# Differential attention block: first score pair of the next query tile issued ahead of the last value product, and the first weight and activation loads split

## The chip, the cores and the metric

One Trainium2 chip, program on 8 of its cores. Each core works alone on one of the 8 batch elements, and nothing is exchanged between them. The metric is the device time of the slowest core in microseconds (us). TensorE does the matrix products, ScalarE the exponentials, VectorE the remaining elementwise work, GpSimd and SyncE issue DMA transfers.

## The reference

Each batch element x has S = 2048 tokens of D = 2048 values; there are 16 heads of 128 dimensions. Per head there are two score matrices, and the value product uses their weighted difference:

```python
q1 = _heads(x @ q1_w.T, B, S)          # likewise k1, q2, k2, v
attn1 = softmax(einsum('bhqd,bhkd->bhqk', q1, k1) / scale)
attn2 = softmax(einsum('bhqd,bhkd->bhqk', q2, k2) / scale)
out = einsum('bhqk,bhkd->bhqd', attn1 - lam * attn2, v)
x = _layernorm(x + out.transpose(0, 2, 1, 3).reshape(B, S, D) @ o_w.T)
q, in_scale = per_token_quant_int8(x)
acc = einsum('bsk,nk->bsn', q, weight)                       # int8 weight
x = _layernorm(x + (acc * in_scale * w_scale[:, 0] + bias).astype(float16))
```

## The kernel before, in words

The program has three blocks, one after the other. Block one is projections and attention for all heads, block two the output projection, the first layer norm, the quantisation and the transposes, block three the second product and layer norm. The change touches block one only, and the host code that packs the weights.

**Loads at the start.** GpSimd issues them, all on one software queue that also turns f32 into bf16: head 0's weights into the first half of `wq` (L155, semaphore sWQ), then the transposed activations `xTb` in four pieces of four 128-row chunks (L158, semaphores sXT to sXT4). Then, behind a wait for the first weights, come head 1's weights (L166), and then the copying of the later blocks' weights through the staging tile `stg` (L176, each transfer behind a wait for the one before). SyncE writes what was staged back to memory (L187). Heads 2 and later load their weights when the head two before has finished its projections. TensorE begins only when all four pieces of `xTb` and head 0's weights have landed.

**A head.** It has a projection part: 16 products of 128 columns for v (L219), then 16 products of 512 columns for q1, k1, q2 and k2 (L231), each a sum over 16 chunks. PSUM tiles `psA` and `psB` take turns, and VectorE copies each result out. `wslice(m, c)` picks the weights of projection m, chunk c; the host packs q1, k1, q2, k2, v in the order 0 to 4. Then comes the attention part, four query tiles (qt, 512 queries each), each over 16 key chunks c. The program calls one such pass a group; there are 64 (16 heads by 4).

**A group's work, one chunk.** `s_issue(qt, c)` makes two score products (L249) into `psA` for an even c and `psB` for an odd one. ScalarE turns the 128x1024 scores into exponentials `pb` (L285). `pv_issue(c)` waits for that and makes four products: two into `pO` (L263, with v and v2 = -lambda v) and two into `pS` (L267, with ones, the row sums). TensorE's order is written out by hand: s(0), s(1), pv(0), s(2), pv(1), ..., s(15), pv(14), pv(15), then the next group's s(0), s(1), pv(0). After pv(15) ScalarE copies `pO` to `oc` (L293) and VectorE copies `pS` to `sc_`, and pv(0) of the next group waits for both copies (semaphores sOC2 and sOC) as well as for its own exponential. ScalarE's program order is: exponential 15, the copy of `pO`, the next group's exponential 0. VectorE does the divisions two groups later.

**Semaphores.** `sS` counts finished score products, and the table `sS_after` tells ScalarE at which count the scores of a (group, chunk) are there. `sEXP` counts exponentials, `sPVD` finished value chunks.

Of the kernel before, what the change touches and what calls it, by code (L numbers as in the profile page):

```python
# [19 lines left out]
NC_ = 16  # L20
NT = 16
QT = 4
# [49 lines left out]
def build_program():  # L72
    nc = bass.Bass("TRN2", target_bir_lowering=False)

    xT_d = nc.dram_tensor("xT", [D, S], F32, kind="ExternalInput").ap()
    x_d = nc.dram_tensor("x", [S, D], F32, kind="ExternalInput").ap()
    wqkv_d = nc.dram_tensor("wqkv", [H, 128, 5 * 16 * 128], F32, kind="ExternalInput").ap()
# [11 lines left out]
    with ExitStack() as top:  # L89
# [16 lines left out]
        with nc.Block() as blk0:  # L106
            @blk0.gpsimd
            def _(g):
                g.memset(ones_sb[:], 1.0)
                g.memset(id_sb[:], 0.0).then_inc(sID, 1)  # L110
                g.wait_ge(sID, 1)
                g.affine_select(
                    out=id_sb[:], in_=id_sb[:],
                    compare_op=OP.not_equal, fill=1.0,
                    base=0, pattern=[[-1, 128]], channel_multiplier=1,
                )

        with ExitStack() as phb:
            Eb = phb.enter_context
            xT_sb = Eb(nc.sbuf_tensor("xTb", [128, NC_ * S], BF16))  # L120
            wq_sb = Eb(nc.sbuf_tensor("wq", [128, 2 * 5 * 16 * 128], BF16))
# [23 lines left out]
            sS_after = {}  # L145
            _cnt = 0
            for _grp in range(H * QT):
                for _c in range(NC_):
                    _cnt += 2
                    sS_after[(_grp, _c)] = _cnt  # L150

            @blk.gpsimd
            def _(g):
                g.wait_ge(sWQ, 0)
                g.dma_start(out=wq_sb[:, 0:10240], in_=wqkv_d[0]).then_inc(sWQ, 16)  # L155
                xtsem = [sXT, sXT2, sXT3, sXT4]
                for qq in range(4):
                    g.dma_start(  # L158
                        out=xT_sb[:].rearrange("p (c t) -> p c t", c=NC_)[:, qq * 4:(qq + 1) * 4, :],
                        in_=xT_d.rearrange("(c p) t -> p c t", p=128)[:, qq * 4:(qq + 1) * 4, :],  # L160
                    ).then_inc(xtsem[qq], 16)
                for h in range(1, H):
                    if h >= 2:
                        g.wait_ge(sPM, (h - 1) * 32)
                    g.wait_ge(sWQ, 16 * h)
                    g.dma_start(out=wq_sb[:, (h % 2) * 10240:(h % 2) * 10240 + 10240],  # L166
                                in_=wqkv_d[h]).then_inc(sWQ, 16)
                    if h == 1:
                        for i in range(2 * NC_):
                            src_ap = (wo_d[(i % NC_) * 128:(i % NC_) * 128 + 128, :]  # L170
                                      if i < NC_ else
                                      wffn_d[(i % NC_) * 128:(i % NC_) * 128 + 128, :])
                            g.wait_ge(sCV, 16 * i)
                            if i >= 2:
                                g.wait_ge(sCS, 16 * (i - 1))
                            g.dma_start(  # L176
                                out=stg_sb[:, (i % 2) * D:(i % 2) * D + D], in_=src_ap
                            ).then_inc(sCV, 16)
# [19 lines left out]
            @blk.tensor  # L198
            def _(te):
                for _s in (sXT, sXT2, sXT3, sXT4):  # L200
                    te.wait_ge(_s, 16)
                for h in range(H):
                    te.wait_ge(sWQ, 16 * (h + 1))
                    if h > 0:
                        te.wait_ge(sEXP, 64 * h)

                    def wslice(m, c):
                        base = (h % 2) * 10240 + (m * 16 + c) * 128
                        return wq_sb[:, base:base + 128]

                    def pdval(g):
                        return g + 1 if g < 16 else g + 2

                    g = 0
                    for tt in range(NT):
                        if h > 0 or g >= 2:
                            te.wait_ge(sPD, h * 33 + pdval(g - 2))
                        for c in range(NC_):
                            mm = te.matmul(  # L219
                                projb[g % 2][:, 0:128],  # L220
                                xT_sb[:, c * S + tt * 128: c * S + tt * 128 + 128],
                                wslice(4, c),
                                start=(c == 0), stop=(c == NC_ - 1),
                            )
                        mm.then_inc(sPM, 1)
                        g += 1
                    for m, _dst in enumerate((q1_sb, k1_sb, q2_sb, k2_sb)):
                        for qt in range(QT):
                            te.wait_ge(sPD, h * 33 + pdval(g - 2))
                            for c in range(NC_):  # L230
                                mm = te.matmul(  # L231
                                    projb[g % 2][:, 0:512],
                                    wslice(m, c),
                                    xT_sb[:, c * S + qt * 512: c * S + qt * 512 + 512],
                                    start=(c == 0), stop=(c == NC_ - 1),
                                )
                            mm.then_inc(sPM, 1)
                            g += 1

                    te.wait_ge(sPD, h * 33 + 33)  # L240
                    for qt in range(QT):
                        grp = h * QT + qt

                        def s_issue(qt_, c):
                            s = (h * QT + qt_) * NC_ + c
                            if s >= 2:
                                te.wait_ge(sEXP, s - 1)
                            for j, (kk, qq) in enumerate(((k1_sb, q1_sb), (k2_sb, q2_sb))):
                                te.matmul(  # L249
                                    sbank[c % 2][:, j * 512:(j + 1) * 512],  # L250
                                    kk[:, c * 128:(c + 1) * 128],
                                    qq[:, qt_ * 512:(qt_ + 1) * 512],
                                    start=True, stop=True,
                                ).then_inc(sS, 1)

                        def pv_issue(cc):
                            te.wait_ge(sEXP, grp * NC_ + cc + 1)
                            if cc == 0 and grp > 0:
                                te.wait_ge(sOC, grp)
                                te.wait_ge(sOC2, grp)  # L260
                            for j, vv in enumerate((v_sb, v2_sb)):
                                pslc = pb_sb[:, (cc % 2) * 1024 + j * 512:(cc % 2) * 1024 + (j + 1) * 512]
                                te.matmul(pO[:, j * 512:(j + 1) * 512], vv[:, cc * 128:(cc + 1) * 128],  # L263
                                          pslc, start=(cc == 0), stop=(cc == NC_ - 1))
                            for j in range(2):
                                pslc = pb_sb[:, (cc % 2) * 1024 + j * 512:(cc % 2) * 1024 + (j + 1) * 512]
                                mm = te.matmul(pS[:, j * 512:(j + 1) * 512], ones_sb[:], pslc,  # L267
                                               start=(cc == 0), stop=(cc == NC_ - 1))
                            mm.then_inc(sPVD, 1)

                        for c in range(NC_):
                            s_issue(qt, c)
                            if c >= 1:
                                pv_issue(c - 1)
                        pv_issue(NC_ - 1)

            @blk.scalar
# [481 lines left out]
```

## Time and profile before

| | |
|---|---|
| median of 2 timed runs | 3433.67 us (3430.9 and 3436.43) |
| the profiled execution, own time | 3430.78 us |
| its span, slowest core (core 1) | 3429.2 us |
| spans of the 8 cores | 3418.0 to 3429.2 us |
| TensorE busy | 3040.7 us, 89% of the span |
| VectorE and ScalarE busy | 1279.4 and 1269.0 us, 37% each |
| mean granted TensorE clock | 0.972 of full speed |

The page of the profile shows one execution on its slowest core. Lines such as L263 are lines of the kernel before. PE is TensorE, PEld its weight loads, ACT is ScalarE, DVE VectorE, POOL GpSimd, SP SyncE. "Idle before" is the time an engine stood still just ahead of an instruction, and what follows the arrow is the event that ended it. A matmul is pipelined: one of 512 columns is listed with 0.38 us, but the next can start 0.216 us after it. A clock of 1.00 is 2.4 GHz and 0.50 is 1.2 GHz; a number between them is a mean over a stretch that has both. The execution took 1.6 us more than its span, which is what lies around the program's first and last instruction.

### The profile page before, as it was taken

The page shows a single profiled execution, that of the slowest core. Times are in us where ns is not written, and L with a number is a line of the kernel's source. Part 1 is how long each engine was busy: PE and PEld are TensorE (multiplying, and loading weights), DVE is VectorE, ACT ScalarE, POOL GpSimd, SP SyncE. Part 2 cuts the span into 40 slices and gives each one's busy share as a digit, 9 for nine tenths or more (in the row PEclk, how much of TensorE's full clock was granted, in tenths as well). Part 3 has the DMA queues.
Part 4 walks back from the last instruction along what each step waited for, and adds up shares of the span by engine and source line. Part 5 has one row for each costly group of instructions (what it writes and reads, how often), then busy time and mean ns, then how long its engine had stood idle before and what let it go on. Part 6 is the DMA issues. An engine that isn't in the chain of part 4 may idle for free. (4 is left out here: it accounts for less than half of the span.)

```text
span 3429.2 us, 45202 instructions; the slowest of 8 cores (3418.0 to 3429.2 us)
## 1 busy us (share of the span) xinstructions
PE 3040.7 (89%) x16640; PEld 1380.5 (40%) x16640; DVE 1279.4 (37%) x1521; ACT 1269.0 (37%) x1283; POOL 37.8 (1%) x75
## 2 busy tenths in 40 slices
PE   1999999999999999999999999999999948884897
PEld 1444444443434343434343434343535313431343
DVE  0122423333333333333333332423232335774476
ACT  0161625252534343434434343435252522331222
POOL 0000000000000000000000000000000000000000
PEclk9999999999999999999999999999999969996898
DMA  9665010101010101020101010101000033443333
GB/s 159 142 184 134 6 33 6 33 6 33 5 33 5 34 4 34 4 34 4 34 4 35 4 34 4 35 4 35 3 5 3 5 111 106 123 122 116 110 117 111
DMA packets 98756, 172.80 MB, mean 50 GB/s; under 512 B 73712, under 2 KB 73712, under 8 KB 92144
## 3 DMA queue, kind: packets, MB, share of 16 engines
q0 software_dynamic: 11328, 75.50, 11.7%
q1 hardware_dynamic: 85200, 91.92, 8.4%
q8 instruction: 141, 2.31, 0.3%
q10 hardware_dynamic: 2016, 2.49, 0.2%
q14 instruction: 71, 0.58, 0.1%
HBM read 174.07 MB, written 50.33 MB: 65 GB/s over the span
## 5 line engine op out<-in xcount | busy, mean ns | idle before, releaser
L285 ACT ACTIVATE pb<-psA 128x1024 bf16<-128x1024 f32 x512 | 524.5, 1025 | 1301.2 <-PE psA L249 1301.2
L267 PE MATMUL pS<-pb,ones 128*128 128x512 bf16 x2048 | 611.0, 380 | 0.0
L285 ACT ACTIVATE pb<-psB 128x1024 bf16<-128x1024 f32 x512 | 524.5, 1024 | 135.1 <-PE psB L249 135.1
L263 PE MATMUL pO<-pb,vv 128*128 128x512 bf16 x1024 | 386.8, 378 | 127.9 <-ACT pb L285 116.3
L231 PE MATMUL psA<-xTb,wq 128*128 128x512 bf16 x2048 | 462.9, 379 | 0.1
L231 PE MATMUL psB<-xTb,wq 128*128 128x512 bf16 x2048 | 462.9, 379 | 0.0
L43 DVE RECIPROCAL r<-sc_ 128x512 f32<-128x512 f32 x128 | 429.2, 3353 | 13.6 <-DVE r L43 0.5
L43 DVE COPY sc_<-pS 128x1024 f32<-128x1024 f32 x64 | 78.4, 1225 | 927.2 <-PE pS L267 927.2
L263 PE MATMUL pO<-pb,v 128*128 128x512 bf16 x1024 | 388.0, 379 | 0.0
L249 PE MATMUL psA<-q,k 128*128 128x512 bf16 x1024 | 306.8, 381 | 17.9 <-DVE k L43 17.9
L263 PEld LDWEIGHTS pO<-pb,vv 128*128 128x128 bf16 x1024 | 98.3, 96 | 517.2 <-issue 508.9
L249 PE MATMUL psB<-q,k 128*128 128x512 bf16 x1024 | 304.9, 379 | 0.0
L231 PEld LDWEIGHTS psB<-xTb,wq 128*128 128x128 bf16 x2048 | 200.4, 98 | 241.6
L267 PEld LDWEIGHTS pS<-pb,ones 128*128 128x128 bf16 x2048 | 197.5, 96 | 246.1 <-issue 3.6
L231 PEld LDWEIGHTS psA<-xTb,wq 128*128 128x128 bf16 x2048 | 199.7, 98 | 238.1 <-issue 0.2
L219 PE MATMUL psA<-wq,xTb 128*128 128x128 bf16 x2048 | 136.5, 220 | 75.7 <-DMA xTb<-xT 72.3
L471 PE MATMUL pattnL<-woS,ocol 128*128 128x512 bf16 x512 | 129.3, 396 | 79.5 <-DMA ocol<-osc 66.5
L660 PE MATMUL pffnA<-wfsb,qT 128*128 128x512 bf16 x512 | 127.7, 409 | 37.6 <-DMA wfsb<-wfb 37.6
L249 PEld LDWEIGHTS psA<-q,k 128*128 128x128 bf16 x1024 | 99.2, 98 | 144.1 <-issue 27.7
L219 PEld LDWEIGHTS psA<-wq,xTb 128*128 128x128 bf16 x2048 | 121.2, 98 | 81.5 <-issue 78.0
L249 PEld LDWEIGHTS psB<-q,k 128*128 128x128 bf16 x1024 | 100.1, 98 | 122.3 <-issue 1.9
L219 PE MATMUL psB<-wq,xTb 128*128 128x128 bf16 x2048 | 136.1, 220 | 2.7 <-issue 2.6
(74 smaller groups left out, 1734.5 us busy)
## 6 DMA issues: line engine op xcount, KB each, us to landing
wq<-wqkv POOLq DMA_DIRECT2D x16, 2560.0 KB, 19.1
xin<-x SPq DMA_DIRECT2D x16, 1024.0 KB, 5.5
out<-oo SPq DMA_DIRECT2D x16, 1024.0 KB, 4.7
xTb<-xT POOLq DMA_DIRECT2D x4, 2048.0 KB, 49.1
stg<-wo POOLq DMA_DIRECT2D x16, 512.0 KB, 6.7
wob<-stg SPq DMA_DIRECT2D x16, 512.0 KB, 2.9
stg<-wffn POOLq DMA_DIRECT2D x16, 512.0 KB, 4.2
wfb<-stg SPq DMA_DIRECT2D x16, 512.0 KB, 2.7
```

The lines of the kernel that those rows point to most:

```text
L43: inst = f(*a, **k)
L219: mm = te.matmul(projb[g % 2][:, 0:128], xT_sb[:, c * S + tt * 128: c * S + tt * 128 + 128], wslice(4, c), start=(c == 0), stop=(c == NC_ ...
L231: mm = te.matmul(projb[g % 2][:, 0:512], wslice(m, c), xT_sb[:, c * S + qt * 512: c * S + qt * 512 + 512], start=(c == 0), stop=(c == NC_ ...
L249: te.matmul(sbank[c % 2][:, j * 512:(j + 1) * 512], kk[:, c * 128:(c + 1) * 128], qq[:, qt_ * 512:(qt_ + 1) * 512], start=True, stop=True, ...
L263: te.matmul(pO[:, j * 512:(j + 1) * 512], vv[:, cc * 128:(cc + 1) * 128], pslc, start=(cc == 0), stop=(cc == NC_ - 1))
L267: mm = te.matmul(pS[:, j * 512:(j + 1) * 512], ones_sb[:], pslc, start=(cc == 0), stop=(cc == NC_ - 1))
L285: sc.activation(pb_sb[:, (c % 2) * 1024:(c % 2) * 1024 + 1024], sbank[c % 2][:], AF.Exp, scale=INV_SQRT_HD,).then_inc(sEXP, 1)
L471: mm = te.matmul(path[half][:, (nt - half * 2) * 512:(nt - half * 2) * 512 + 512], ocol_sb[:, (tt % 2) * 2048 + c * 128:(tt % 2) * 2048 + ...
L660: mm = te.matmul(pffn[tt % 2][:, nt * 512:(nt + 1) * 512], qT_sb[:, c * S + tt * 128: c * S + tt * 128 + 128], wf_sb[:, c * D + nt * 512: ...
```

## The change

Three edits, all in block one.

1. TensorE's order at the three query tile borders inside a head: the next tile's s(0) is issued between pv(14) and pv(15), where it had followed pv(15). The border from one head to the next stays as it was. The loop that fills `sS_after` is rewritten in the same way; since the score products keep their order among themselves, its numbers come out as before.
2. Loads: head 0's weights come in two pieces, 4096 of the 10240 columns first, with the other 6144 behind two of the four activation pieces and behind a wait for the first piece. One more landing is counted on sWQ, so the waits on it grow by 16.
3. The host packs v first (index 0), and then q1, k1, q2, k2 (1 to 4). TensorE's indices follow.

```diff
             for _grp in range(H * QT):
+                _qt = _grp % QT
                 for _c in range(NC_):
-                    _cnt += 2
-                    sS_after[(_grp, _c)] = _cnt
+                    if _qt == 0 or _c >= 1:
+                        _cnt += 2
+                        sS_after[(_grp, _c)] = _cnt
+                    if _qt < QT - 1 and _c == NC_ - 1:
+                        _cnt += 2
+                        sS_after[(_grp + 1, 0)] = _cnt
...
-                g.wait_ge(sWQ, 0)
-                g.dma_start(out=wq_sb[:, 0:10240], in_=wqkv_d[0]).then_inc(sWQ, 16)
                 xtsem = [sXT, sXT2, sXT3, sXT4]
...
+                g.dma_start(out=wq_sb[:, 0:4096], in_=wqkv_d[0, :, 0:4096]).then_inc(sWQ, 16)
+                g.dma_start(out=xtv[:, 0:4, :], in_=xdv[:, 0:4, :]).then_inc(sXT, 16)
+                g.dma_start(out=xtv[:, 4:8, :], in_=xdv[:, 4:8, :]).then_inc(sXT2, 16)
+                g.wait_ge(sWQ, 16)
+                g.dma_start(out=wq_sb[:, 4096:10240], in_=wqkv_d[0, :, 4096:10240]).then_inc(sWQ, 16)
+                g.dma_start(out=xtv[:, 8:12, :], in_=xdv[:, 8:12, :]).then_inc(sXT3, 16)
+                g.dma_start(out=xtv[:, 12:16, :], in_=xdv[:, 12:16, :]).then_inc(sXT4, 16)
                 for h in range(1, H):
                     if h >= 2:
                         g.wait_ge(sPM, (h - 1) * 32)
-                    g.wait_ge(sWQ, 16 * h)
+                    g.wait_ge(sWQ, 16 * (h + 1))
...
                 for h in range(H):
-                    te.wait_ge(sWQ, 16 * (h + 1))
+                    te.wait_ge(sWQ, 16 * (h + 2))
...
-                                wslice(4, c),
+                                wslice(0, c),
...
-                                    wslice(m, c),
+                                    wslice(m + 1, c),
...
                         for c in range(NC_):
-                            s_issue(qt, c)
+                            if qt == 0 or c >= 1:
+                                s_issue(qt, c)
                             if c >= 1:
                                 pv_issue(c - 1)
+                            if qt < QT - 1 and c == NC_ - 1:
+                                s_issue(qt + 1, 0)
                         pv_issue(NC_ - 1)
```

On TensorE, at the border from the first to the second query tile of head 0, the kernel before has this order (`psA<-q,k` and `psB<-q,k` are score products, `pO<-pb` and `pS<-pb` value products and row sums):

```order
L249 MATMUL psB<-q,k 128x512 [waits sEXP]
L249 MATMUL psB<-q,k 128x512
L263 MATMUL pO<-pb,vv 128x512 [waits sEXP]
L263 MATMUL pO<-pb,v 128x512
L267 MATMUL pS<-pb,ones 128x512 x2
L263 MATMUL pO<-pb,vv 128x512 [waits sEXP]
L263 MATMUL pO<-pb,v 128x512
L267 MATMUL pS<-pb,ones 128x512 x2
L249 MATMUL psA<-q,k 128x512 [waits sEXP]
L249 MATMUL psA<-q,k 128x512
L249 MATMUL psB<-q,k 128x512 [waits sEXP]
L263 MATMUL pO<-pb,vv 128x512 [waits sEXP,sOC,sOC2]
```

```order
L256 MATMUL psB<-q,k 128x512 [waits sEXP]
L256 MATMUL psB<-q,k 128x512
L270 MATMUL pO<-pb,vv 128x512 [waits sEXP]
L270 MATMUL pO<-pb,v 128x512
L274 MATMUL pS<-pb,ones 128x512 x2
L256 MATMUL psA<-q,k 128x512 [waits sEXP]
L256 MATMUL psA<-q,k 128x512
L270 MATMUL pO<-pb,vv 128x512 [waits sEXP]
L270 MATMUL pO<-pb,v 128x512
L274 MATMUL pS<-pb,ones 128x512 x2
L256 MATMUL psB<-q,k 128x512 [waits sEXP]
L270 MATMUL pO<-pb,vv 128x512 [waits sEXP,sOC,sOC2]
```

The second list is the changed kernel at the same place, where the lines have other numbers (L256, L270 and L274 for L249, L263 and L267). The psA score pair has moved from behind the last value chunk to ahead of it; its wait, for an exponential of the closing group, is already met by the value chunk before it. On GpSimd, in the start of block one, the difference between the two is this (- before, + changed):

```order
-L155 DMA wq<-wqkv 128x10240
-L158 DMA xTb<-xT 128x4x2048 x4
-L166 DMA wq<-wqkv 128x10240
...
+L162 DMA wq<-wqkv 128x4096
+L163 DMA xTb<-xT 128x4x2048
+L164 DMA xTb<-xT 128x4x2048
+L166 DMA wq<-wqkv 128x6144
+L167 DMA xTb<-xT 128x4x2048
+L168 DMA xTb<-xT 128x4x2048
+L173 DMA wq<-wqkv 128x10240
```

The same bytes are issued in six transfers that had been issued in five, and head 1's weights stay behind all of them. ScalarE's and VectorE's instructions keep their order.

## Rows read from the trace of the kernel before

**Rows 1.** The page, parts 1 and 2 (busy time; 40 slices of the span).
```profile
PE 3040.7 (89%) x16640; PEld 1380.5 (40%) x16640; DVE 1279.4 (37%) x1521; ACT 1269.0 (37%) x1283; POOL 37.8 (1%) x75
...
PE   1999999999999999999999999999999948884897
PEclk9999999999999999999999999999999969996898
```

**Rows 2.** Waits of TensorE, whole span (us in total, times, longest us).
```profile
PE pO L263 <- ACT pb L285: 116.3, 136, 2.1
PE psA L219 <- DMA xTb<-xT: 72.3, 1, 72.3
```

**Rows 3.** Timeline of the border between two query tiles, core 1, 674 to 680 us.
```profile
675.03 1.02 ACT L285 ACTIVATE pb<-psB 128x1024 bf16<-128x1024 f32 x1 [0.27 <-PE psB L249]
...
675.34 0.59 PE L267 MATMUL pS<-pb,ones 128*128 128x512 bf16 x2
...
676.20 0.38 PE L263 MATMUL pO<-pb,vv 128*128 128x512 bf16 x1 [0.27 <-ACT pb L285]
...
676.63 0.59 PE L267 MATMUL pS<-pb,ones 128*128 128x512 bf16 x2
...
677.06 0.59 PE L249 MATMUL psA<-q,k 128*128 128x512 bf16 x2
...
677.37 1.01 ACT L293 COPY oc<-pO 128x1024 f32<-128x1024 f32 x1 [1.31 <-PE pS L267]
...
677.49 0.59 PE L249 MATMUL psB<-q,k 128*128 128x512 bf16 x2
678.28 1.03 ACT L285 ACTIVATE pb<-psA 128x1024 bf16<-128x1024 f32 x1
...
679.66 0.38 PE L263 MATMUL pO<-pb,vv 128*128 128x512 bf16 x1 [1.58 <-ACT pb L285]
```

**Rows 4.** Timeline, TensorE, start of head 5's attention part (no low clock behind it).
```profile
653.36 0.59 PE L249 MATMUL psA<-q,k 128*128 128x512 bf16 x2 [1.12 <-DVE k L43]
...
655.48 0.38 PE L263 MATMUL pO<-pb,vv 128*128 128x512 bf16 x1 [1.10 <-ACT pb L285]
```

**Rows 5.** Windows at the starts of the 15 later attention parts, core 1 (PEclk is third from the end).
```profile
821.00:829.00 8.00, 6.74 (x30) 2.58 (x30) 7.69 (x4) 5.10 (x6) 0.12 (x1) 1.00 0.86 147
989.00:997.00 8.00, 6.78 (x23) 2.50 (x24) 7.69 (x4) 3.99 (x4) 0.10 (x1) 0.79 0.90 148
```

**Rows 6.** Windows over the rest of the attention part, 15 heads, first and last (same columns).
```profile
328.00:409.00 81.00, 74.85 (x326) 28.14 (x325) 30.02 (x18) 57.84 (x58) 0.00 (x0) 1.00 0.12 23
...
2683.00:2763.00 80.00, 73.67 (x321) 27.68 (x320) 30.02 (x18) 57.11 (x57) 0.00 (x0) 1.00 0.02 5
```

**Rows 7.** Timeline, TensorE, first value product of the program, core 1.
```profile
151.00 0.38 PE L263 MATMUL pO<-pb,vv 128*128 128x512 bf16 x1 [2.12 <-ACT pb L285]
```

**Rows 8.** Windows 148 to 156 us, core 1, then core 6 (TensorE alone: busy, PEclk, DMA).
```profile
148.00:156.00 8.00, 5.88 (x20) 0.79 0.73 165
...
148.00:156.00 8.00, 7.12 (x32) 1.00 0.74 197
```

**Rows 9.** Timeline, head 7 from its first value product, with a low clock behind it.
```profile
991.22 0.38 PE L263 MATMUL pO<-pb,vv 128*128 128x512 bf16 x1 [1.10 <-ACT pb L285]
...
1014.80 1.01 ACT L293 COPY oc<-pO 128x1024 f32<-128x1024 f32 x1 [1.31 <-PE pS L267]
```

**Rows 10.** Timeline, GpSimd's DMA issues at the start.
```profile
2.75 0.66 POOL L155 DMA_DIRECT2D wq<-wqkv  x1 [0.86 <-POOLq L106]
3.41 3.00 POOL L158 DMA_DIRECT2D xTb<-xT  x4
23.23 0.55 POOL L166 DMA_DIRECT2D wq<-wqkv  x1 [16.82 <-DMA wq<-wqkv]
```

**Rows 11.** Windows 0 to 23 and 23 to 72 us, all engines (last two: DMA share, GB/s).
```profile
0.00:23.00 23.00, 0.00 (x0) 0.00 (x0) 0.20 (x1) 0.00 (x0) 4.49 (x12) 1.00 0.81 127
23.00:72.00 49.00, 0.00 (x0) 0.00 (x0) 0.00 (x0) 0.00 (x0) 1.09 (x2) 1.00 1.04 172
```

More of the change, by code:

```diff
@@ L147, in build_program @@
             for _grp in range(H * QT):
+                _qt = _grp % QT
                 for _c in range(NC_):
-                    _cnt += 2
-                    sS_after[(_grp, _c)] = _cnt
+                    if _qt == 0 or _c >= 1:
[4 more added lines that the diff above has]
+                        sS_after[(_grp + 1, 0)] = _cnt
             @blk.gpsimd
             def _(g):
-                g.wait_ge(sWQ, 0)
-                g.dma_start(out=wq_sb[:, 0:10240], in_=wqkv_d[0]).then_inc(sWQ, 16)
                 xtsem = [sXT, sXT2, sXT3, sXT4]
[L157 to L161, printed above, removed]
+                xtv = xT_sb[:].rearrange("p (c t) -> p c t", c=NC_)
+                xdv = xT_d.rearrange("(c p) t -> p c t", p=128)
+                g.dma_start(out=wq_sb[:, 0:4096], in_=wqkv_d[0, :, 0:4096]).then_inc(sWQ, 16)
[5 more added lines that the diff above has]
+                g.dma_start(out=xtv[:, 12:16, :], in_=xdv[:, 12:16, :]).then_inc(sXT4, 16)
                 for h in range(1, H):
@@ L727, in head_major @@
         return wt.reshape(16, 128, 16, 128).transpose(2, 1, 0, 3)
-    parts = [head_major(w) for w in (L0_attn_q1_w, L0_attn_k1_w, L0_attn_q2_w,
-                                     L0_attn_k2_w, L0_attn_v_w)]
+    parts = [head_major(w) for w in (L0_attn_v_w, L0_attn_q1_w, L0_attn_k1_w,
+                                     L0_attn_q2_w, L0_attn_k2_w)]
     wqkv = np.ascontiguousarray(np.stack(parts, axis=2))
```

## The prediction

> **What bounds the kernel now.** I read the page first. TensorE is busy for 3040.7 of 3429.2 us, and in 32 of the 40 slices at nine tenths or more [rows 1]. The reader is to see that a change can only win where TensorE stands still or runs at a lower clock. Next the waits of TensorE: 116.3 us in 136 pieces for exponentials, longest 2.1 us, and one wait of 72.3 us at the start, ended by the last activation piece [rows 2]. These are the places that the two edits touch. Then the timeline of one border between query tiles, and the granted clock around such borders and around the starts of the heads' attention parts.
>
> **The border, before.** There are 16 x 3 = 48 borders of the kind that the change touches. In [rows 3] pv(14)'s last pair starts at 675.34. At 0.216 us a product it leaves TensorE free at 675.34 + 2 x 0.216 = 675.77. pv(15) starts at 676.20, because its exponential ran from 675.03 to 676.05 and the release takes 0.15 us. That is a hole of 0.43 us. Then pv(15) (4 x 0.216 = 0.86), s(0) at 677.06, s(1) at 677.49, free at 677.92. The next pv(0) starts at 679.66: a hole of 1.74 us. So there are two holes, 2.17 us in all, with 1.72 us of work between them. The second hole is set by ScalarE: pv(15) ends, then the copy of pO at 677.37, then exponential 0 at 678.28, which ends at 679.31, then the release.
>
> **The border, after.** s(0), two products, 0.43 us, is put ahead of pv(15). It starts at 675.77 and leaves TensorE free at 676.20, the very time at which pv(15) is released. So pv(15) is not delayed, s(0) costs nothing there, and the first hole is gone. pv(15) ends as before. s(1) now starts at 677.06, not 677.49, and TensorE is free at 677.49. But exponential 0 gains nothing from scores that are ready earlier: on ScalarE it stands behind the copy of pO, which waits for pv(15). The copy still starts at 677.37, exponential 0 at 678.28, pv(0) at 679.66. The second hole grows by what the first lost: 679.66 - 677.49 = 2.17 us in one piece. Sum of this part at an unchanged clock: 48 x 0 = 0 us. From below: were the chain a little shorter than the holes show, nothing is gained, since ScalarE sets it. The gain is bounded at 48 x 0.43 = 20.7 us, if exponential 0 did profit. From above: were pv(15) pushed by the rounding of the two equal times, some 0.03 us, it is 1.4 us. I take 0. At the border from head to head nothing is changed.
>
> **The clock.** This is the term that is not zero. Behind some idle stretches of TensorE the granted clock falls to the lower level, and the trace has three cases around mine.
> - The start of a head's attention part has a hole of 1.12 us before s(0) (waiting for VectorE) and one of 1.10 us before pv(0), by the modelled ends. A product is listed with 0.38 us and the next could follow after 0.216, so by starts, as above, each hole is 0.16 us longer: 1.28 and 1.26 us, 2.54 us in all with 0.86 us of work between [rows 4]. Behind 4 of these 15 starts on core 1 the granted clock of the next stretch is 0.79 over 8 us, which is 3.4 us at 1.2 GHz; behind the other 11 it is 1.00 ([rows 5], one of each kind).
> - The touched borders as they are, 0.43 and 1.74 us (0.27 and 1.58 as listed) with 1.72 us of work between: 15 windows over the rest of each later head's attention part all show 1.00, so none of their 45 borders is followed by the low level ([rows 6], first and last of 15).
> - The program's first value product stands behind one hole that reads 2.12 us (2.28 by starts, 2.12 + 0.16), after a shorter hole for VectorE [rows 7]. Here the clock fell on 7 of the 8 cores; core 6 alone shows 1.00 ([rows 8], one of each).
> My new hole of 2.17 us in one piece lies between the second case (0 of 45) and the third (7 of 8), near the first (4 of 15), whose total is longer but divided. I take one in three, a little above the first case because the piece is undivided: 48 / 3 = 16 falls.
>
> **The price of a fall.** From the first value product to the copy of pO takes 677.37 - 655.48 = 21.89 us in head 5 without a fall [rows 3, 4], and 1014.80 - 991.22 = 23.58 us in head 7 with one [rows 9]. The difference is 1.69 us, as it should be for 3.4 us at half speed. In all 16 x 1.69 = 27.0 us. Ends: 0 falls, 0 us; a fall at every border, 48 x 1.69 = 81.1 us.
>
> The Trainium skill, "TensorE: Matmul & The Clock Gate", in the section "Why this matters for your kernels", asks only that idle gaps between bursts of matmuls stay under about 3 us; by it a hole of 2.17 us is harmless and this term would be 0. The rows do not agree with it as a safe limit: the clock fell behind a hole of 2.28 us and behind pairs of 1.28 and 1.26 us. The same page, in "A second HAM failure mode: psum-queue depth-cycling", says that short idle moments between groups of matmuls can be enough to make the clock go down and up again, which is what the rows show here.
>
> **The loads.** The same bytes go through the same queue: weights first, activations after. TensorE's wait is still for all four activation pieces, and now for both weight pieces, so it starts when the whole 11.0 MB (2.6 of weights, 8.4 of activations, in bf16) is there. Before, that is at 72.3 us [rows 2]. GpSimd's new wait for the first piece (1.05 MB; at the 127 GB/s of the first 23 us [rows 11] some 8 us) holds back the second weight piece and everything behind it on GpSimd's queue: two activation pieces, head 1's weights and the staging. Meanwhile two activation pieces, 4.2 MB, are queued, 24 us of work at 172 GB/s [rows 11], so the DMA engines don't run dry. Each issue takes 0.6 to 0.75 us of GpSimd [rows 10], hidden as well; without that cover the one extra issue costs 0.7 us. Head 1's weights, issued at 23.23 before, are issued after the second piece lands, at some 45 us, while two activation pieces still queue ahead; they land when they did. Bounds: if the slow first 23 us ran at the later rate, 23 x (1 - 127/172) = 6 us are gained; if the engines ran dry once, 2 us are lost. I take 0. That v's weights now come first saves nothing, since no product starts on them alone, and the new indices only name other addresses: 0 us.
>
> **Sum.** The profiled execution took 3430.8 us. 3430.8 + 0 (border) + 27.0 (clock) + 0 (loads) = 3457.8 us, call it 3458. The median of the runs shown is 3433.7, 2.9 us above the profiled one, so a measured median may stand a few us higher.
>
> **Rivals.**
> - *Nothing happens* (3431 to 3437, centre 3434). The border is a tie on both ends and the clock doesn't mind a hole of 2.17 us. For it: 0 of 45 behind the same idle total. Against it: the two cases where the clock fell behind similar holes. Chance 0.20. It is the case that the rule of the Trainium skill, "TensorE: Matmul & The Clock Gate", "Why this matters for your kernels", would have come out: no fall, 3431 from the profiled run.
> - *The moved pair pays* (3410 = 3430.8 - 20.7). It needs exponential 0 to start earlier by the 0.43 us. Against it: ScalarE's order, copy then exponential, with the copy's start fixed by pv(15) in [rows 3]. A start of TensorE before 72 us would be of this kind too, worth up to 6 us by the bound above; against that speak the waits for all pieces. Chance 0.05.
> - *A fall behind every border* (3430.8 + 81.1 = 3512, 2.4% slower). It decides if an unbroken 2.17 us is always enough, as 2.28 us (after another hole) was on 7 of 8 cores. From about 41 of 48 borders (69 / 1.69) the loss passes 2%. Against it: behind 2.54 us in two pieces the clock held 11 times of 15, and each fall delays what follows, so chances hardly repeat evenly. Chance 0.04.
> - *The forecast*, some 5 to 30 falls: 3439 to 3482. Chance 0.71.
>
> **How the numbers follow.** The likeliest case gives 3458. The range for 8 in 10 takes in the upper part of "nothing happens" and the bulk of the forecast: from 3433 to 3476, where 3476 is 27 falls. A measurement of this kernel can tell about 2%, 69 us, from no change. Faster by over that: the paying pair is worth 0.6% only, so 0.01. Slower by over that: the fall behind every border, 0.04. Within 2%: the rest, 0.95.
>
> **What would show it.** In the changed kernel's timeline of a border: pv(15) directly behind s(0) with hardly any idle, the copy of pO about 1.2 us after it, and before pv(0) an idle that reads about 2.0 us where 1.58 stood. The waits for exponentials in total stay near 116 us plus or minus 10. The windows behind the borders show clocks under 1.00 at a third of them; the time from one copy of pO to the next is 24.2 us without and 25.9 us with a fall. The first product stands at 72 us as before. I am wrong if the clock is 1.00 behind all borders (then 3434), if pv(0) comes sooner than 3.4 us after pv(15) starts (then ScalarE didn't set it), or if the first product moves by more than 3 us.

## The result, and the profile after

| | before | changed |
|---|---|---|
| median of all executions | 3432.72 us (10) | 3455.16 us (12) |
| lowest | 3430.9 us | 3450.36 us |
| ratio changed to before | | 1.0056, 95% interval 1.0045 to 1.0068 |
| profiled execution, span of the slowest core | 3429.2 us (core 1) | 3450.6 us (core 3) |
| TensorE busy in it | 3040.7 us | 3059.5 us |

The change makes the kernel 0.56% slower, some 19 us. The medians are over all executions, among them some in which the cores of one die show a lower granted clock and take longer; the ratios leave those out, so ratios are quoted from here on.

The page, parts 1 and 2, of the changed kernel answers to [rows 1]:

```profile
PE 3059.5 (89%) x16640; PEld 1388.9 (40%) x16640; DVE 1279.1 (37%) x1521; ACT 1270.1 (37%) x1283; POOL 38.4 (1%) x76
...
PE   1999999999999999999999999999999948884897
PEclk9999999999999999999999999999999979996898
```

The reader is to see how little there is to see: the same 16640 products take 18.8 us longer, the other engines take what they took to within 1.1 us (PEld, which loads TensorE's weights, takes 8.4 us more), and of the 40 digits of the clock one differs, by a tenth and outside block one. Next the waits of TensorE, which answer to [rows 2] (us in total, times, longest us):

```profile
PE pO L270 <- ACT pb L295: 122.2, 88, 2.1
PE psA L226 <- DMA xTb<-xT: 72.6, 1, 72.6
```

The wait at the start has the same length. The waits for exponentials are 88 pieces, not 136: 48 short ones are gone, one for each border, and yet their total has grown by 6 us rather than shrunk. Most of that growth is in the listing: the two holes of a border read 0.27 and 1.58 us before, the one hole reads 2.01, while by starts it is 2.17 us in both. Where the short waits went stands in the timeline of the same border as in [rows 3], here on core 3:

```profile
675.79 1.02 ACT L295 ACTIVATE pb<-psB 128x1024 bf16<-128x1024 f32 x1 [0.27 <-PE psB L256]
...
676.52 0.59 PE L256 MATMUL psA<-q,k 128*128 128x512 bf16 x2
676.96 0.38 PE L270 MATMUL pO<-pb,vv 128*128 128x512 bf16 x1
...
677.82 0.59 PE L256 MATMUL psB<-q,k 128*128 128x512 bf16 x2
678.13 1.01 ACT L303 COPY oc<-pO 128x1024 f32<-128x1024 f32 x1 [1.31 <-PE pS L274]
...
679.04 1.03 ACT L295 ACTIVATE pb<-psA 128x1024 bf16<-128x1024 f32 x1
...
680.42 0.38 PE L270 MATMUL pO<-pb,vv 128*128 128x512 bf16 x1 [2.01 <-ACT pb L295]
```

s(0) at 676.52 and pv(15) at 676.96 stand back to back (2 x 0.216 us and a hundredth apart). From pv(15) to pv(0) it is 680.42 - 676.96 = 3.46 us, exactly as before (679.66 - 676.20 in [rows 3]). The listed wait grew from 1.58 to 2.01 us.

The granted clock behind six borders in a row (windows of 6 us, each laid near the border's next value product, core 3; PEclk is third from the end):

```profile
680.00:686.00 6.00, 5.53 (x25) 2.19 (x26) 5.90 (x2) 4.06 (x5) 0.00 (x0) 1.00 0.00 0
706.00:712.00 6.00, 5.97 (x21) 2.21 (x20) 5.69 (x4) 3.08 (x3) 0.00 (x0) 0.72 0.00 0
730.00:736.00 6.00, 5.39 (x24) 2.13 (x24) 5.90 (x2) 4.22 (x5) 0.00 (x0) 1.00 0.01 3
851.00:857.00 6.00, 5.55 (x25) 2.22 (x26) 5.90 (x2) 4.03 (x5) 0.00 (x0) 1.00 0.01 3
875.00:881.00 6.00, 5.41 (x18) 2.14 (x19) 5.90 (x2) 3.20 (x4) 0.00 (x0) 0.72 0.01 3
901.00:907.00 6.00, 5.42 (x24) 2.13 (x24) 5.90 (x2) 4.19 (x5) 0.00 (x0) 1.00 0.00 0
```

0.72 over 6 us is 3.4 us at 1.2 GHz; before, no border had that [rows 6]. What one costs can be read from ScalarE's copies of pO, one a group (timeline of ScalarE, core 3):

```profile
849.10 1.01 ACT L303 COPY oc<-pO 128x1024 f32<-128x1024 f32 x1 [1.31 <-PE pS L274]
...
873.29 1.01 ACT L303 COPY oc<-pO 128x1024 f32<-128x1024 f32 x1 [1.31 <-PE pS L274]
...
899.26 1.01 ACT L303 COPY oc<-pO 128x1024 f32<-128x1024 f32 x1 [1.31 <-PE pS L274]
```

The group without a fall takes 24.19 us, the next one, with a fall, 25.97. Over all cores the periods come in two kinds, 24.19 and 24.47 us, which both kernels have, and with a fall 25.69 and 25.97. So a fall behind a border costs 1.50 us.

The stretches of 1.2 GHz in the attention part, counted in the clock records of all 8 cores (48 borders and 15 later head starts on each; "attention" is the time from the program's first value product to the start of pv(15) of the last group, mean of the cores; the fall that 7 cores have at the program's first value product before, and 4 in the changed kernel, is in neither count):

| | falls behind borders | behind later head starts | attention, mean |
|---|---|---|---|
| before | 0 of 384 | 30 of 120 | 2618.1 us |
| changed | 87 of 384 | 55 of 120 | 2638.7 us |

87 x 1.50 + 25 x 1.69 (the price in [rows 9]) = 173 us over 8 cores, 21.6 us a core; the attention part grew by 20.6, and the mean core's span by 20.3 (from 3423.4 to 3443.7). The whole loss is there. On the loads, GpSimd's issues in the changed kernel answer to [rows 10]:

```profile
2.70 0.66 POOL L162 DMA_DIRECT2D wq<-wqkv  x1 [0.80 <-POOLq L106]
...
13.53 0.55 POOL L166 DMA_DIRECT2D wq<-wqkv  x1 [8.66 <-DMA wq<-wqkv]
...
48.07 0.55 POOL L173 DMA_DIRECT2D wq<-wqkv  x1 [32.50 <-DMA wq<-wqkv]
```

The first piece landed at some 13.5 us, and head 1's weights were issued at 48, not at 23; the first product came at 72.6 us against 72.3.

### The profile page after: what moved, and what is told of

The parts are those of the page before. It is cut to its first block and busy times, and to the rows that moved or that the text cites. A ratio compares the mean times of both kernels' runs of the same rounds, so it can differ in the third digit from the quotient of the medians.

```text
span 3450.6 us, 45203 instructions; the slowest of 8 cores (3436.8 to 3450.6 us)
## 1 busy us (share of the span) xinstructions
PE 3059.5 (89%) x16640; PEld 1388.9 (40%) x16640; DVE 1279.1 (37%) x1521; ACT 1270.1 (37%) x1283; POOL 38.4 (1%) x76
## 5 line engine op out<-in xcount | busy, mean ns | idle before, releaser
L274 PE MATMUL pS<-pb,ones 128*128 128x512 bf16 x2048 | 617.7, 383 | 0.0
L270 PE MATMUL pO<-pb,vv 128*128 128x512 bf16 x1024 | 393.7, 384 | 133.3 <-ACT pb L295 122.2
L270 PE MATMUL pO<-pb,v 128*128 128x512 bf16 x1024 | 393.9, 385 | 0.0
L256 PE MATMUL psA<-q,k 128*128 128x512 bf16 x1024 | 309.4, 384 | 17.9 <-DVE k L43 17.9
L256 PE MATMUL psB<-q,k 128*128 128x512 bf16 x1024 | 309.7, 384 | 0.0
L270 PEld LDWEIGHTS pO<-pb,vv 128*128 128x128 bf16 x1024 | 99.2, 97 | 513.7 <-issue 504.9
L274 PEld LDWEIGHTS pS<-pb,ones 128*128 128x128 bf16 x2048 | 199.9, 98 | 254.3 <-issue 18.1
L226 PE MATMUL psA<-wq,xTb 128*128 128x128 bf16 x2048 | 136.8, 220 | 76.0 <-DMA xTb<-xT 72.6
L256 PEld LDWEIGHTS psA<-q,k 128*128 128x128 bf16 x1024 | 99.6, 98 | 145.3 <-issue 29.7
L256 PEld LDWEIGHTS psB<-q,k 128*128 128x128 bf16 x1024 | 101.2, 99 | 125.5 <-issue 7.6
```

The lines of the kernel that those rows point to most:

```text
L226: mm = te.matmul(projb[g % 2][:, 0:128], xT_sb[:, c * S + tt * 128: c * S + tt * 128 + 128], wslice(0, c), start=(c == 0), stop=(c == NC_ ...
L256: te.matmul(sbank[c % 2][:, j * 512:(j + 1) * 512], kk[:, c * 128:(c + 1) * 128], qq[:, qt_ * 512:(qt_ + 1) * 512], start=True, stop=True, ...
```

## The experiments

Each edit is shown against the kernel named.

**e1, the loads alone.** The changed kernel with TensorE's border order put back:

```diff
-                            if qt == 0 or c >= 1:
-                                s_issue(qt, c)
+                            s_issue(qt, c)
                             if c >= 1:
                                 pv_issue(c - 1)
-                            if qt < QT - 1 and c == NC_ - 1:
-                                s_issue(qt + 1, 0)
```

> Only the split loads and the new weight order, with TensorE's border order as before. Clock theory: the time is that of the kernel before, 3433 us within 3 us, and at the 48 borders inside the heads the granted clock never falls. Rival 'the loads cost it' (GpSimd waits longer, later transfers collide with other work): some 3450 to 3455 us.

Measured: ratio 1.0001 (0.9989 to 1.0013). The same kernel was run once more for a profile:

> The kernel of e1 once more, for a profile. Clock theory: no stretch of 1.2 GHz behind any of the 48 borders on any core, the holes there 1.74 us as in the kernel before, and the first product at 72 us within 2 us. Rival 'the loads cost it': a first product later than 75 us, or waits in the attention part that the kernel before hasn't.

In that profile no core has a fall behind any of its 48 borders, the head starts have 30 falls of 120 as before, and the waits are those of the kernel before:

```profile
PE pO L270 <- ACT pb L292: 115.9, 136, 2.1
...
PE psA L226 <- DMA xTb<-xT: 73.7, 1, 73.7
```

The loads neither cost nor bring anything that can be told within 0.13%, 4 us.

**e2, the border order alone.** The kernel before with the same loop of the change put in, and nothing else.

> Only TensorE's new border order, with the loads as before. Clock theory: the whole loss is here, 3452 to 3458 us, with an undivided wait of about 2.0 us before each next value chunk and 10 to 18 stretches of 1.2 GHz per core behind the borders. Rival 'the loads cost it': 3433 us.

Measured: ratio 1.0063 (1.0050 to 1.0077), the loss of the full change (1.0056) within its interval. Falls: 90 behind borders (10 to 12 a core), 61 behind head starts. TensorE's waits for exponentials are those of the changed kernel:

```profile
PE pO L263 <- ACT pb L288: 121.5, 86, 2.1
```

That the loss is the border's is shown by e1 and e2 together.

**e3, more work in the hole.** The changed kernel, with one redundant score pair at each border:

```diff
+                            if qt > 0 and c == 1:
+                                te.wait_ge(sEXP, (h * QT + qt) * NC_)
+                                for _j, (_k, _q) in enumerate(((k1_sb, q1_sb), (k2_sb, q2_sb))):
+                                    te.matmul(
+                                        psB[:, _j * 512:(_j + 1) * 512],
+                                        _k[:, 128:256],
+                                        _q[:, qt * 512:(qt + 1) * 512],
+                                        start=True, stop=True,
+                                    )
                             if qt == 0 or c >= 1:
                                 s_issue(qt, c)
```

> The changed kernel plus one redundant pair of score products (0.43 us of TensorE time) at each of the 48 borders, issued ahead of s(1) into the same tile and with the same result. It adds work and shortens the undivided hole from 2.17 to 1.74 us, while ScalarE's chain stays as it is. Clock theory: the falls behind the borders go away and the time returns to 3430 to 3437 us, although more work is done. Rival 'TensorE's issue order itself costs about 0.4 us a border': 3455 us or, with the added 48 x 0.43 us, up to 3475 us.

Measured: ratio 1.0008 (0.9988 to 1.0028). TensorE does 48 x 0.43 = 21 us more work per core than in the changed kernel and the program is about 17 us faster. The wait before pv(0) is back at 1.58 us (timeline, e3):

```profile
682.96 0.38 PE L270 MATMUL pO<-pb,vv 128*128 128x512 bf16 x1 [1.58 <-ACT pb L304]
```

and the falls behind borders are 0 of 384, with 35 of 120 behind head starts. This is the run that tells the clock from the order: the order is that of the changed kernel, only the hole is shorter.

**e4, ScalarE's order as well.** The changed kernel, with exponential 0 of the next tile ahead of the copy of pO (`exp_issue` holds the wait and the exponential as they were):

```diff
                 for grp in range(H * QT):
                     for c in range(NC_):
-                        s = grp * NC_ + c
-                        sc.wait_ge(sS, sS_after[(grp, c)])
...
+                        if grp % QT == 0 or c >= 1:
+                            exp_issue(grp, c)
+                    if grp % QT < QT - 1:
+                        exp_issue(grp + 1, 0)
                     sc.wait_ge(sPVD, NC_ * (grp + 1))
```

> The changed kernel, and ScalarE's order changed too: the next tile's exponential 0 ahead of the copy of pO at the 48 borders. If ScalarE's order is what kept the moved score pair from paying, exponential 0 starts some 1.8 us earlier and runs while pv(15) runs, the copy of pO starts 0.1 us later, and pv(0) then waits for the copies alone: 0.6 to 0.8 us earlier at each border, 29 to 38 us in all, and the hole is 1.4 to 1.6 us, so the clock holds: 3394 to 3404 us. Rival 'VectorE's copy of pS (1.23 us) sets the end of the hole anyway': under 10 us gained, 3425 us or more.

Measured: ratio 0.9936 (0.9920 to 0.9953), 22 us faster than before, less than the 29 to 38 expected. The border in the timeline, core 2:

```profile
675.51 1.02 ACT L294 ACTIVATE pb<-psA 128x1024 bf16<-128x1024 f32 x1 [0.27 <-PE psA L256]
675.59 0.38 PE L270 MATMUL pO<-pb,v 128*128 128x512 bf16 x1 [0.24 <-issue]
...
676.55 1.01 ACT L309 COPY oc<-pO 128x1024 f32<-128x1024 f32 x1
676.64 1.23 DVE L43 COPY sc_<-pS 128x1024 f32<-128x1024 f32 x1 [16.40 <-PE pS L274]
...
678.12 0.38 PE L270 MATMUL pO<-pb,vv 128*128 128x512 bf16 x1 [1.29 <-DVE sc_ L43]
```

Exponential 0 now runs beside pv(15) and is done when the copy of pO begins. pv(15)'s first product is missing from this trace and started one step, 0.22 us, ahead of the 675.59 shown, so from pv(15) to pv(0) it is 678.12 - 675.37 = 2.75 us instead of 3.46: 0.71 us at each border, 34 us in all. The border did what was expected, and no border is followed by a fall. The missing 12 us is at the head starts, which e4 does not touch: 83 of 120 are followed by a fall (30 in the kernel before), 5 on core 2 and 15 of 15 on core 4. The 53 more are 53 x 1.69 / 8 = 11 us a core. The windows of core 4 at the first two of them:

```profile
318.00:326.00 8.00, 6.87 (x25) 2.59 (x25) 7.58 (x5) 4.76 (x5) 0.00 (x0) 0.79 0.89 172
486.00:494.00 8.00, 7.97 (x29) 3.09 (x30) 6.47 (x5) 4.27 (x5) 0.00 (x0) 0.79 1.07 202
```

Core 4 is the slowest (3418.0 us), core 2 has 3395.0.

**e5, the head starts filled too.** e4, and two redundant score pairs ahead of s(1) at the start of each head:

```diff
+                            if qt == 0 and c == 1:
+                                if h > 0:
+                                    te.wait_ge(sEXP, h * QT * NC_)
+                                for _ in range(2):
...
                             if qt == 0 or c >= 1:
                                 s_issue(qt, c)
```

> The kernel of e4 and two redundant score pairs (0.86 us) in the 1.26 us hole ahead of the first value product of each head's attention part. In e4 no border inside a head was followed by a fall, but 5 to 15 head starts per core were, where the kernel before had 3 or 4. Clock theory: with 0.40 us of that hole left the falls at head starts go to about 0, which at 1.69 us each is 8 us on the least and 25 us on the most disturbed core, the slowest core gains some 20 us against e4: ratio to the kernel before 0.987 to 0.990. Rival 'the spread over the cores in e4 has another source': no gain, 0.993 to 0.995.

Measured: ratio 0.9883 (0.9867 to 0.9900), and no fall at all in the attention part of any core. The start of a head, TensorE alone, core 1 (the four products of L284 are the redundant ones):

```profile
648.90 0.59 PE L256 MATMUL psA<-q,k 128*128 128x512 bf16 x2 [1.12 <-DVE k L43]
649.33 1.02 PE L284 MATMUL psB<-q,k 128*128 128x512 bf16 x4
650.19 0.59 PE L256 MATMUL psB<-q,k 128*128 128x512 bf16 x2
651.03 0.38 PE L270 MATMUL pO<-pb,vv 128*128 128x512 bf16 x1 [0.24 <-issue]
```

From s(0) to pv(0) it is 651.03 - 648.90 = 2.13 us, as in [rows 4] (655.48 - 653.36 = 2.12): the redundant pairs lie wholly in the hole. Only one start on each core takes 2.28 us. Against e4 the mean core's attention part is 17.5 us shorter, and 83 falls are 83 x 1.69 / 8 = 17.5 us.

**e6, ScalarE's order alone.** The kernel before with the ScalarE edit of e4.

> ScalarE's order alone (exponential 0 ahead of the copy of pO), with TensorE's order and the loads of the kernel before. Then exponential 0 waits for s(0), which is issued behind pv(15), and the copy waits behind it: it starts 1.3 us later and pv(0) 0.4 us later at each border, 20 us in all, and the hole grows to 2.1 to 2.2 us, so falls come behind the borders: 3460 to 3480 us, slower than either kernel. Rival 'ScalarE's order is what helps, the moved pair isn't needed': under 3433 us.

Measured: ratio 1.0029 (1.0015 to 1.0043), slower, as the first half said, but less than I expected, and for a reason that I had wrong twice. The border, core 1:

```profile
682.16 0.38 PE L263 MATMUL pO<-pb,vv 128*128 128x512 bf16 x1 [0.46 <-ACT pb L284]
...
684.69 1.01 ACT L299 COPY oc<-pO 128x1024 f32<-128x1024 f32 x1
...
685.84 0.38 PE L263 MATMUL pO<-pb,vv 128*128 128x512 bf16 x1 [1.79 <-ACT oc L299]
```

From pv(15) to pv(0) it is 3.68 us, 0.22 more than before and not 0.4, 10 us in all, since pv(0) came 0.14 us behind the end of the copy where I had counted 0.35. And the hole, 1.79 us as listed or 1.95 by starts, not the 2.1 to 2.2 expected, is followed by a fall at none of 384 borders (40 of 120 head starts have one). But the rival is refuted: ScalarE's order without the moved pair loses, the moved pair without ScalarE's order loses, and together they gain.

**e7, the best version.** e5, with pv(0)'s two waits apart:

```diff
                             if cc == 0 and grp > 0:
-                                te.wait_ge(sOC, grp)
                                 te.wait_ge(sOC2, grp)
...
+                            if cc == 0 and grp > 0:
+                                te.wait_ge(sOC, grp)
                             for j in range(2):
...
                                 mm = te.matmul(pS[:, j * 512:(j + 1) * 512], ones_sb[:], pslc,
```

> The kernel of e5, and pv(0) waits for VectorE's copy of pS only ahead of the row sums, not ahead of its first product. In e4 that copy ended last (pv(0) 0.25 us behind its end, 0.56 us behind the end of the copy of pO). Expected: pv(0) 0.2 to 0.3 us earlier at the 48 borders, 10 to 15 us, ratio 0.983 to 0.987. Rival 'the row sums then wait instead': no gain against e5.

Measured: ratio 0.9827 (0.9810 to 0.9843), 1.7% faster than the kernel before and again without a fall in the attention part. That is 19 us less than e5, more than the 10 to 15 expected: from pv(15) to pv(0) it is 2.38 us instead of 2.75, so each border gives 0.37 us and not 0.2 to 0.3. TensorE's wait at the borders is now for the copy of pO (timeline of core 2, then the waits of TensorE):

```profile
668.11 0.38 PE L269 MATMUL pO<-pb,vv 128*128 128x512 bf16 x1
...
670.49 0.38 PE L269 MATMUL pO<-pb,vv 128*128 128x512 bf16 x1 [0.93 <-ACT oc L321]
```

```profile
PE pO L269 <- ACT oc L321: 44.2, 48, 0.9
```

**e8, the kernel before with its head starts filled.** The redundant pairs of e5 in the kernel before, nothing else.

> The kernel before with nothing changed but two redundant score pairs (0.86 us) in the hole ahead of the first value product of each head's attention part. Clock theory: its falls at head starts, 3 or 4 per core and one more at the first head on most cores, go to 0, and the attention part of the mean core gets shorter by 3.75 x 1.69 = 6 us: ratio 0.997 to 0.999. Rival 'redundant work costs its time': 16 x 0.86 = 14 us longer, ratio 1.004.

Measured: ratio 0.9989 (0.9979 to 1.0000). No fall is left in the attention part of any core, and this part of the mean core takes 2610.8 us where it took 2618.1, 7.3 us less, with 14 us more work done. The change in the total is at the edge of what was measured; the attention part and the clock records show the cause.

## Why the prediction was right

- *The forecast.* Clock falls behind the borders, 3458 us. Measured 3455.16, and the ratio on the profiled 3430.8 us gives 3450. The direction and the cause are right, and the time is in the range of 3433 to 3476. That it lands so near the forecast is luck in part: one in three was a guess between three cases and not a sum, and its excess was partly made up by a term that I had left out.
- *The border at an unchanged clock, 0 us.* Right: 3.46 us from pv(15) to pv(0) in both kernels, and e3, which has the new order and no falls behind borders, has ratio 1.0008. At four borders in five the moved pair fills the short hole to the hundredth, and at the others, where the short hole was 0.62 us and not 0.43, it leaves 0.18; the long hole grows by the whole 0.43.
- *Falls, 16 at the borders.* The kind was right and the number too high: 87 of 384 is 10.9 a core, 23% and not one in three. A term was missing: I put the starts of heads at nothing because no instruction moves there, but falls behind them went from 30 to 55 of 120, 3.1 more a core. 10.9 + 3.1 = 14.0 falls.
- *The price, 1.69 us.* Right at head starts, from where it was taken (1.64 us is the mean over the 55 of the changed kernel); 1.50 us at borders. The two errors have the same sign, and the missing term the other: 10.9 x 1.50 + 3.1 x 1.69 = 21.6 us against my 27.0.
- *The loads, 0 us.* Right, shown by e1. Head 1's weights were issued at 48 us (I said 45).
- *"Nothing happens"* fell with 87 falls. With it fell, for this kernel, the rule of the Trainium skill, "TensorE: Matmul & The Clock Gate", "Why this matters for your kernels", which asks only that gaps between matmuls stay under about 3 us: the gaps here are 2.17 us, and e3 shows that shortening them to 1.74 takes the loss away.
- *"The moved pair pays"* fell as argued, and e4 shows what it lacked: ScalarE's order. With both orders changed the borders give 34 us, and e6 shows that ScalarE's order alone loses.
- *"A fall behind every border"* fell: 9 to 12 of 48 on a core.

Why just these borders and not others are followed by a fall, and why more head starts are, stays open: a fall delays the rest of the core by 1.5 us, so the borders on one core are not independent draws.

## What to carry to other kernels

Moving work ahead of a wait pays only if the engine at the end of the chain takes it up earlier: follow the program order of that engine too, and change both or neither. Where a hole can't be closed, look at the granted clock behind it before joining two short holes into one, since here 0.43 + 1.74 us apart were followed by no fall and 2.17 us in one piece cost 0.6%. If such a hole remains, redundant products into a tile that is about to be written anyway are worth a try: here two or four of them, 0.216 us each, in a hole that outlasted them held the clock at no cost that the runs show (e3, e5, e8).

## What was not expected of the hardware

- How sharp it is: an undivided hole of 1.95 us (e6, with a shorter one of 0.44 to 0.62 us ahead of pv(15)) was followed by a fall at 0 of 384 borders, one of 2.17 us at 87 of 384.
- That an edit at one place changes the falls at another. e4 left the head starts alone, and their falls went from 30 of 120 to 83, from 3 or 4 a core to between 5 and 15. They stand mostly in unbroken runs: on core 2 at heads 2 to 6, on core 1 at heads 7 to 15 (counted from 0). What starts such a run no run here shows. The core with 15 falls took 3418.0 us and one with 5 took 3395.0; of these 23.0 us the attention part has 14.5, about 1.45 us for each of the 10 more falls, and the rest is not explained by them. So a gain elsewhere can be eaten by a third (12 of 34 us) by the clock at places that were not edited, and the counts of falls belong in every comparison.
